# Layer one: which engine raises the softmax sums of five small heads, and when four large copies leave

### What is the reference?

```python
qh, kh, vh = split_heads(sh @ wq.T), split_heads(enc @ wk.T), split_heads(enc @ wv.T)   # 8 heads of 32
scores = jnp.einsum('bhqd,bhkd->bhqk', qh, kh) / math.sqrt(hd)
probs = jax.nn.softmax(scores, axis=-1)
standard_out = jnp.einsum('bhqk,bhkd->bhqd', probs, vh)
...
for wqm, wkm, wvm in ((wq0, wk0, wv0), (wq1, wk1, wv1)):                                # 2 big heads of 128
    sc = jnp.einsum('bqd,bkd->bqk', msh @ wqm.T, enc @ wkm.T) / math.sqrt(qm.shape[-1])
    parts.append(jnp.einsum('bqk,bkd->bqd', jax.nn.softmax(sc, axis=-1), enc @ wvm.T))
```

### What does the change do?

In group one, heads 3 and 4 are summed by accumulating DMAs: SyncE issues a plain DMA of 1 MB that copies the tiles of t = 0 into the sums, then GpSimd issues one accumulating DMA of 1 MB for each t from 1 to 6, each waiting for the one before. In group two, the same is done for head 4 alone, with 0.5 MB. GpSimd adds heads 1 and 2 of both groups, VectorE adds head 3 of group two. The four 1 MB copies of the big heads go out one after the other during group two, instead of all at its start.

```diff
-    POOL_TILES = 6
-    def by_pool(hd, t):
-        return hd in bigs or any(hd in group[0:2] or (hd == group[2] and t < POOL_TILES) for group in heads)
+    DMA_HEADS = (2, 1)
+    by_dma = [heads[g][HG - DMA_HEADS[g]:] for g in range(G)]
+    DMA_ADDS = NT - 2
+    def by_pool(hd):
+        return hd in bigs or any(hd in group[:HG // 2] for group in heads)
...
-            def move_big(n):
-                sp.wait_ge(big_low.sem, big_low.at(n, 2 * BIG))
-                slots.wait_full(sp, n, f"s_{heads[0][HG - 1]}_{NT - 1}")
-                for b in range(BIG):
-                    sp.dma_start(stack[0][:, :, b].bitcast(F32), comb[:, 2 * b:2 * b + 2]).then_inc(big_hi_moved[b].sem, 16)
-                    sp.dma_start(stack[0][:, :, BIG + b].bitcast(F32), qkm[:, :, b]).then_inc(big_lo_moved[b].sem, 16)
+            def begin_sums(n, g):
+                sp.wait_ge(exped.sem, exped.at(n, tile_at[heads[g][HG - 1], 0] + 1))
+                sp.sem_inc(beginning.sem, 1)
+                if g:
+                    slots.wait_full(sp, n, "den_g0")
+                else:
+                    sp.wait_ge(vecs.sem, vecs.done(n, "msh1"))
+                first = HG - DMA_HEADS[g]
+                at = tile_at[heads[g][first], 0] % RING
+                sp.dma_start(acc[:, first:HG], pr[:, at:at + DMA_HEADS[g]]).then_inc(sums_begun.sem, 16)
...
-                for hd in moved_rows[:-BIG]:
+                for hd in heads[0][:-1]:
                     row(n, hd)
-                move_big(n)
+                begin_sums(n, 0)
+                for hd in heads[1][:-1]:
+                    row(n, hd)
+                sp.wait_ge(big_low.sem, big_low.at(n, 2 * BIG))
+                slots.wait_full(sp, n, f"s_{heads[0][HG - 1]}_{NT - 1}")
+                move_hi(n, 0)
+                begin_sums(n, 1)
+                for b in range(BIG):
+                    slots.wait_full(sp, n, f"s_{heads[1][0]}_{2 + 2 * b}")
+                    if b:
+                        move_lo(n, 0)
+                    else:
+                        move_hi(n, 1)
+                slots.wait_full(sp, n, f"s_{heads[1][0]}_{NT - 2}")
+                move_lo(n, 1)
...
+            def raise_sums(n, g, t):
+                pool.wait_ge(exped.sem, exped.at(n, tile_at[heads[g][HG - 1], t] + 1))
+                if t > 1:
+                    pool.wait_ge(sums_raised.sem, sums_raised.at(n, 16 * (g * DMA_ADDS + t - 1)))
+                else:
+                    pool.wait_ge(sums_begun.sem, sums_begun.at(n, 16 * (g + 1)))
+                pool.sem_inc(raising.sem, 1)
+                first = HG - DMA_HEADS[g]
+                at = tile_at[heads[g][first], t] % RING
+                pool.dma_start(acc[:, first:HG], pr[:, at:at + DMA_HEADS[g]], accum_op=ALU.add).then_inc(sums_raised.sem, 16)
...
                     for j in range(HG):
                         if (heads[g][j], t) in adds[0]:
                             add(n, heads[g][j], t, acc[:, j])
+                    if 0 < t < NT - 1:
+                        raise_sums(n, g, t)
...
+                    elif before not in added_by:
+                        g = int(before[0] in heads[1])
+                        if before[1]:
+                            act.wait_ge(sums_raised.sem, sums_raised.at(n, 16 * (g * DMA_ADDS + before[1])))
+                        else:
+                            act.wait_ge(sums_begun.sem, sums_begun.at(n, 16 * (g + 1)))
...
+                pe.wait_ge(sums_raised.sem, sums_raised.at(n, 16 * (g + 1) * DMA_ADDS))
...
-                        if k and j % 2:
-                            prev_g, prev_t = steps[k - 1]
-                            own = [i for i in range(HG) if (heads[prev_g][i], prev_t) in adds[1]]
-                            if j // 2 < len(own):
-                                group_add(n, prev_g, own[j // 2], prev_t)
+                        if t > 1 and j == 1:
+                            group_add(n, g, HG // 2, t - 1)
```

More of the change, by code:

```diff
@@ L231, in layer0 @@
     ROW_BIG1 = 4
-    POOL_TILES = 6
-    def by_pool(hd, t):
-        return hd in bigs or any(hd in group[0:2] or (hd == group[2] and t < POOL_TILES) for group in heads)
+    DMA_HEADS = (2, 1)
[3 more added lines that the diff above has]
+        return hd in bigs or any(hd in group[:HG // 2] for group in heads)
     def summed_by_pe(hd, t):
         return hd not in bigs and t == NT - 1
-    added_by = {tile: 0 if by_pool(*tile) else 1 for tile in tiles}
-    adds = [[tile for tile in tiles if tile[1] and added_by[tile] == e and not summed_by_pe(*tile)] for e in range(2)]
-    added_at = {(hd, t): adds[added_by[hd, t]].index((hd, max(t, 1))) + 1 for hd, t in tiles if not summed_by_pe(hd, t)}
+    added_by = {(hd, t): 0 if by_pool(hd) else 1 for hd, t in tiles if not any(hd in group for group in by_dma)}
+    adds = [[tile for tile in tiles if tile[1] and added_by.get(tile) == e and not summed_by_pe(*tile)] for e in range(2)]
+    added_at = {(hd, t): adds[e].index((hd, max(t, 1))) + 1 for (hd, t), e in added_by.items() if not summed_by_pe(hd, t)}
     front = ["stat_pre", "stat_norm", "c1", "c2", "c3", "q0", "k0", "q1", "v0", "v1"]
@@ L375, in layer0 @@
         added = [sig("added_pool", len(adds[0])), sig("added_vector", len(adds[1]))]
+        sums_begun = sig("sums_begun", G * 16)
+        sums_raised = sig("sums_raised", G * DMA_ADDS * 16)
+        beginning = sig("sums_beginning", G)
+        raising = sig("sums_raising", G * DMA_ADDS)
         inverted = sig("inverted", G + BIG)
@@ L411, in fill_stack, with move_hi, move_lo @@
                               .then_inc(stacked[g].sem, 16)
-            def move_big(n):
-                sp.wait_ge(big_low.sem, big_low.at(n, 2 * BIG))
-                slots.wait_full(sp, n, f"s_{heads[0][HG - 1]}_{NT - 1}")
-                for b in range(BIG):
-                    sp.dma_start(stack[0][:, :, b].bitcast(F32), comb[:, 2 * b:2 * b + 2]).then_inc(big_hi_moved[b].sem, 16)
-                    sp.dma_start(stack[0][:, :, BIG + b].bitcast(F32), qkm[:, :, b]).then_inc(big_lo_moved[b].sem, 16)
+            def begin_sums(n, g):
[8 more added lines that the diff above has]
+                sp.dma_start(acc[:, first:HG], pr[:, at:at + DMA_HEADS[g]]).then_inc(sums_begun.sem, 16)
+            def move_hi(n, b):
+                sp.dma_start(stack[0][:, :, b].bitcast(F32), comb[:, 2 * b:2 * b + 2]).then_inc(big_hi_moved[b].sem, 16)
+            def move_lo(n, b):
+                sp.dma_start(stack[0][:, :, BIG + b].bitcast(F32), qkm[:, :, b]).then_inc(big_lo_moved[b].sem, 16)
             def entry(n, follows):
@@ L827, in group_den @@
                 for e in range(2):
-                    last = [tile for tile in adds[e] if tile[0] in heads[g]][-1]
-                    pe.wait_ge(added[e].sem, added[e].at(n, added_at[last]))
+                    last = [tile for tile in adds[e] if tile[0] in heads[g]][-1:]
+                    for tile in last:
+                        pe.wait_ge(added[e].sem, added[e].at(n, added_at[tile]))
+                pe.wait_ge(sums_raised.sem, sums_raised.at(n, 16 * (g + 1) * DMA_ADDS))
                 pe.wait_ge(exped.sem, exped.at(n, tile_at[heads[g][HG - 1], NT - 1] + 1))
```

### Where does the old version spend its time?

The page is one execution under the profiler, slowest core; times in us unless marked ns, Lnnn a source line. Parts: engine busy times, 40 slices in busy tenths (PEclk is TensorE's granted clock), DMA queues, the critical chain, the costliest instruction groups (busy, mean ns, idle before and its releaser), DMA issues. The chain is left out here.

```text
span 4013.4 us, 40186 instructions
## 1 busy us (share of the span) xinstructions
PE 3450.9 (86%) x13616; PEld 2022.4 (50%) x13616; DVE 2596.3 (65%) x2238; ACT 1416.7 (35%) x1487; POOL 1634.7 (41%) x685
## 2 busy tenths in 40 slices
PE   5889889899899889889899896999999699387876
PEld 2444444444444444444444443777777588265654
DVE  2766856766766866866866853677777533466766
ACT  1352442352352352352452442222222121244443
POOL 1553553453453453553553562333333200234335
PEclk8999999999999999999999997999999799598988
DMA  2111111211211211111111111000000200201000
GB/s 82 43 43 47 49 43 43 53 43 43 53 43 43 53 43 43 53 43 45 51 43 48 37 43 43 11 31 31 21 21 32 97 3 1 111 21 39 24 31 32
DMA packets 50076, 168.34 MB, mean 42 GB/s; under 512 B 9056, under 2 KB 10080, under 8 KB 49632
## 3 DMA queue, kind: packets, MB, share of 16 engines
q1 hardware_dynamic: 47712, 157.56, 12.7%
q0 software_dynamic: 2176, 8.39, 0.5%
HBM read 48.21 MB, written 33.55 MB: 20 GB/s over the span
## 5 line engine op out<-in xcount | busy, mean ns | idle before, releaser
L1021 DVE TENSOR_REDUCE l_mcol<-l_slot 128x1 f32<-128x1024 f32 x640 | 765.5, 1219 | 380.1 <-PE l_slot L722 368.9
L497 POOL TENSOR_TENSOR l_sums<-l_sums,l_probs 128x1024 f32<-128x1024 f32 x320 | 845.0, 2641 | 177.2 <-ACT l_probs L582 156.2
L722 PE MATMUL l_slot<-l_stack 96*128 96x512 f32 (+2 forms) x2304 | 776.2, 458 | 110.8 <-DVE l_mcol L1021 45.2
L582 ACT ACTIVATE l_probs<-l_slot 128x1024 f32<-128x1024 f32 x640 | 637.5, 1024 | 615.3 <-PE l_slot L722 302.6
L722 PEld LDWEIGHTS l_slot<-l_stack 96*128 96x128 f32 (+2 forms) x2304 | 412.2, 200 | 562.1 <-ACT l_probs L582 216.3
L817 PE MATMUL l_out<-l_probs,l_v 128*32 128x512 f32 x2048 | 282.2, 627 | 0.0
L858 PE MATMUL l_out<-l_probs,l_v 128*128 128x512 f32 x512 | 249.0, 612 | 28.9 <-ACT l_probs L582 28.9
L497 POOL TENSOR_TENSOR l_sums<-l_probs 128x1024 f32<-128x1024 f32 x64 | 152.4, 2381 | 275.0 <-ACT l_probs L582 264.8
L849 PE MATMUL l_slot<-l_stack 128*128 128x512 f32 x768 | 259.5, 446 | 0.0
L1035 DVE TENSOR_TENSOR l_sums<-l_sums,l_probs 128x1024 f32<-128x1024 f32 x96 | 231.0, 2406 | 2.2 <-POOL l_sums L497 2.2
L504 POOL TENSOR_TENSOR l_qm_km<-l_qm_km,l_combined 128x1024 fp32r<-128x1024 f32 x32 | 75.4, 2355 | 340.2 <-ACT l_combined L629 340.2
(11 more groups left out here) (274 smaller groups left out, 6071.5 us busy)
## 6 DMA issues: line engine op xcount, KB each, us to landing
l_stack<-l_probs SPq DMA_DIRECT2D x384, 128.0 KB, 2.6
l_x<-x SPq DMA_DIRECT2D x32, 1024.0 KB, 4.9
l_stack<-l_combined SPq DMA_DIRECT2D x16, 1024.0 KB, 6.5
l_stack<-l_qm_km SPq DMA_DIRECT2D x16, 1024.0 KB, 8.0
l_combined<-x SPq DMA_DIRECT2D x8, 1024.0 KB, 5.9
x<-l_qm_km SPq DMA_DIRECT2D x8, 1024.0 KB, 4.0
x<-l_res SPq DMA_DIRECT2D x8, 1024.0 KB, 4.0
x<-l_x SPq DMA_DIRECT2D x8, 1024.0 KB, 4.1
```

What stands on the lines that cost most here:

```text
L497: pool.tensor_tensor(dst, dst if t > 1 else pr[:, tile_at[hd, 0] % RING], pr[:, tile_at[hd, t] % RING], ALU.add)\
L582: act.activation(pr[:, e % RING], slots.tile(f"s_{hd}_{t}")[:], ACT.Exp, scale=scale).then_inc(exped.sem, 1)
L722: mm = pe.matmul(out, l, r[:, h * HALF:(h + 1) * HALF], start=i == 0, stop=i == len(left) - 1)
L1021: dve.tensor_reduce(mcol[:, i, t:t + 1], slots.tile(job)[:], AX.X, ALU.max).then_inc(slots.free_sem(job), 1)
```

### How fast was the old version?

| what | before |
|---|---|
| time, median of 3 runs | 4011.17 us |
| the profiled execution: time, span | 4015.09 us, 4013.4 us |
| TensorE busy over the span | 3450.9 us (86%) |
| VectorE busy | 2596.3 us (65%) |
| GpSimd busy | 1634.7 us (41%) |
| ScalarE busy | 1416.7 us (35%) |
| mean granted TensorE clock | 0.939 |
| VectorE row maxima in layer one | 640, 1219 ns each |
| GpSimd adds onto a sum | 320, 2641 ns each |
| VectorE adds onto a sum | 96, 2406 ns each |

### What happened to the run time?

Change in run time: -1.1%.

The changed kernel took 3966.68 us (median of 4 runs, 3966.24 to 3968.43) beside 4010.38 us for the kernel before (4 runs), a ratio of 0.9893 with a 95% interval of 0.9876 to 0.9910: 43.7 us less, or 5.5 us an image. The profiled execution's span is 3965.3 us.

The account below looks back on a forecast made before the run. VectorE was taken to pace group one, GpSimd to be tightest in group two, TensorE to bound the stretch between. (5 + 3 - 1) x 8 images = 56 us off 4011 gave 3955 us, range 3900 to 4020.

Parts of the forecast that it names:

- Group one, forecast 5 us an image: Group one's steps: without VectorE's adds and one GpSimd add, a step falls to TensorE's busy time, about 6.9 us; 5 us.
- Group two, forecast 3 us an image: Group two: five of GpSimd's 17 adds go against six DMA issues; 2.5 us of waits and part of the clock dip.
- Spreading these brings nothing.: Stretch between the groups: TensorE-bound at 11.78 of 12 us beside the 4 MB copies, so spreading the copies gains nothing.
- The DMAs, forecast to take off 1 us an image: Accumulating 1 MB DMAs, estimated at 8 to 9 us each, form a chain nearly as tight as TensorE; cost 1 us an image.
- The strongest way to a slower kernel: Group one's six chained DMAs take over 10 us each, steps last 10.3 us, 100 us added: 4111 us; slower, chance 0.18.

### Why was the prediction right in its sum and wrong in parts of it?

**The sum.** Forecast were 3955 us (3900 to 4020), 56 us less; measured were 3966.7 us, 43.7 us less. The main cause of the measured gain is that in group one VectorE's adds no longer wait behind GpSimd's, which had made them up to 3.12 us long: with group one's DMAs alone, and group two's sums as before, the kernel took 3977.4 us against 4013.7, 36 us less. By the stretches of the eight images it is 27 us; the other 9 lie where the code did not change. The main cause of what is missing is a wait that the change made in group two: VectorE's first add there. Moved one instruction ahead, with nothing else changed, it left a kernel of 3935.6 us, about 31 us less than the change as made. That 43.7 is as near to 56 as it is, is in part luck: one term was too large, and in another a gain that was more than forecast and a loss that was not forecast nearly cancelled.

**Group one, forecast 5 us an image, measured 3.4.** That TensorE would set the pace was right, the size was not. The forecast counted as gain all the time that TensorE idled in the steps, 5.3 us in 41, with a step falling from 8.2 to 6.9 us. In the change TensorE still idles 3.0 us in 38: a step lasts 7.3 us with TensorE busy 6.70, and the rest is short waits of 0.26 to 0.34 us, twice a step, for an exponential to free a slot. Nor had every step lasted 8.2 us before, only the last three; the mean of seven was 7.8 us, and 0.5 us off each is what group one gave. That VectorE set the pace before was right only with GpSimd beside it: in the slow steps its add started about 0.35 us after one of GpSimd's had begun, and ended 1.08 us after that one's end. With one add a step left on VectorE and two on GpSimd, the add took about 1.7 us instead of 3.12 and group one 68.8 us, against 68.0 in the change and 71.4 before. With three adds on GpSimd and none on VectorE, it took 68.5.

The Trainium skill, SBUF — State Buffer, section "Who interferes with whom", says that a VectorE instruction with two inputs in SBUF contends with GpSimd's reads of SBUF, and that a row reduction does not contend. The trace agrees: the adds onto the sums take 1.22 to 4.15 us depending on GpSimd, and the row maxima 1.20 to 1.23 us in every kernel.

**Group two, forecast 3 us an image, measured 3.0, by luck.** Fewer waits for GpSimd and a smaller dip of the clock were expected, and both came, larger than forecast: exponentials waited 70.8 us for GpSimd's sums in the eight stretches of group two before and 1.9 us after, 8.6 us less an image where 2.5 us had been taken, and the granted clock in group two rose from 0.89 to 0.96. Without the new wait the relief is worth nearly 7 us an image (group two takes 39.2 us instead of 46.1 with the add moved). The step that failed is that the remaining adds of VectorE were taken as free. The change gave VectorE head three in place of head four, whose tile is asked for one exponential sooner, and its first add starts 0.3 to 0.4 us after one of GpSimd's: it takes 3.4 us, an exponential waits 3.3 us for it in each of the eight images, and in the image looked at TensorE idles 2.1 us. In each of the eight the clock then stands at its lower level for 3.4 us, and with the add moved it does so in none.

**"Spreading these brings nothing."** As transfers, the copies cost nothing: with one of them moved away from the slow add, the add still took 3.40 us and the kernel 3971.9 us. But sending all four together gave 3948.5 us. The copy that begins group two's sums then landed 8.3 us after its issue instead of 3.0, GpSimd's next adds came later, and VectorE's add got ahead of them (1.22 us) in seven of eight images. The spread cost time through an order of events, not through bandwidth.

The same section of the Trainium skill says that DMA traffic never contends with a compute engine. The trace agrees, as far as this one add shows it: 308 and 148 GB/s beside it gave 3.41 and 3.40 us.

**The DMAs, forecast to take off 1 us an image.** No run shows this term by itself. What can be seen is near it: exponentials waited for DMAs 6.1 us in the whole layer, 0.8 us an image. An accumulating 1 MB DMA landed in 7.1 us in the median (8 to 9 had been estimated), the slowest in 9.2, and its issue kept GpSimd 0.89 us. The strongest way to a slower kernel, a chain of DMAs of over 10 us each, did not come: with a median of 7.1 us against steps of 7.3 us it stayed just clear.

### What carries over to other kernels?

When adds are moved from one engine to another, look at the last moment at which each remaining add may end, not only at the engine's busy share: here one add in an image, over which an exponential waited 3.3 us, cost about as much (31 us) as all that was taken away in group one brought (27 to 36 us). An engine that is 98% busy need not be a limit while a ring absorbs its lag: with three adds a step and an issue, 8.14 us of work, GpSimd still let six steps go by at 7.3 us each. And one that looks like the limit may be so only because a neighbour slows it. Where moving transfers changes the time, check what order of instructions they changed before blaming their bytes.

### What did the runs show of the hardware that was not expected?

A 1 MB accumulating DMA inside SBUF landed in 7.1 us in the median, beside 4.6 to 6.2 us for plain copies of the same size in the same kernel, and 0.5 MB in 4.6 us, beside 3.0.

How long VectorE's add takes is set by where it falls against GpSimd's. In all eight kernels, 412 of VectorE's adds onto a sum in layer one started while one of GpSimd's ran, and every one of them ended 1.08 to 1.16 us after the end of that one, as if it had waited it out and then done its own work. With no add of GpSimd beside it, it took 1.22 us. From the traces' single records, in us (one fence row can hold two adds of GpSimd):

| where | VectorE's add starts | GpSimd's add beside it | VectorE's add ends | it took |
|---|---|---|---|---|
| before the change, group one | 786.17 | 785.83 to 788.21 | 789.29 | 3.12 |
| the change, first add of group two | 812.65 | 812.30 to 814.99 | 816.09 | 3.44 |
| that add one instruction ahead | 803.60 | 802.90 to 805.30 | 806.38 | 2.78 |
| one add of VectorE a step in group one | 773.85 | 772.05 to 774.43 | 775.51 | 1.67 |
| copies together, seventh image | 1972.35 | 1972.75 to 1975.41 | 1976.50 | 4.15 |
| copies together, first image | 224.24 | 224.67 to 227.70 | 225.46 | 1.22 |

The last two rows show that VectorE's add does not win by merely starting first. Both started about 0.4 us ahead of GpSimd's. Over all kernels 39 adds started ahead of one of GpSimd's that began before they ended: the 31 that were ahead by 0.42 us or more all took 1.22 us, seven that were ahead by 0.16 to 0.40 us took 3.93 to 4.15 us and ended 1.09 us after GpSimd's, and one that was ahead by 0.05 us took 1.22 us. VectorE's and GpSimd's timelines with the copies together, in the seventh image and in the first:

```profile
1972.35 4.15 DVE L1082 TENSOR_TENSOR l_sums<-l_probs 128x1024 f32<-128x1024 f32 x1
```

```profile
1972.13 0.89 POOL L535 DMA_DIRECT2D l_sums<-l_probs  x1 [0.67 <-DMA l_sums<-l_probs]
1972.75 5.97 POOL L522 TENSOR_TENSOR l_sums<-l_sums,l_probs 128x1024 f32<-128x1024 f32 x2
```

```profile
224.24 1.22 DVE L1082 TENSOR_TENSOR l_sums<-l_probs 128x1024 f32<-128x1024 f32 x1
```

```profile
224.67 5.50 POOL L522 TENSOR_TENSOR l_sums<-l_sums,l_probs 128x1024 f32<-128x1024 f32 x2
```

The seventh image was 6.6 to 7.8 us longer in group two than the six before it. Less than a tenth of a microsecond in the order of two engines thus decides 3 us of an add and, through the wait and the clock, some 7 us of an image.
